# Twelve expert blocks taken from the first ten batches, placed beside the routing of the last six, in a kernel of cross attention and eight experts

### Which function is being tuned?

```python
def xcond(enc, dec, src_len, p_t, W_a, W_c):       # dec = layernorm(x)
    mask = (idx < max(p_t - 16, 0)) | (idx > min(p_t + 16, src_len))
    score = where(mask, -1e9, einsum('nqh,hk,nlk->nql', dec, W_a, enc))
    align = softmax(score) * exp(-(idx - p_t) ** 2 / 128)
    context = einsum('nql,nlh->nqh', align, enc)
    return tanh(concatenate([context, dec]) @ W_c.T)

def ffn(x, w12, w3, gate_w):                        # x = layernorm(x)
    top_scores, top_idx = top_k(einsum('btd,ed->bte', x, gate_w), 2)
    probs = softmax(top_scores)                     # 0 for the six other experts
    h1, h2 = split(x @ w12[e].T)                    # 2 x 512, for each expert e
    y = sum over e of probs[e] * ((silu(h1) * h2) @ w3[e].T)
    return y

x = x + xcond(ctx_1024, layernorm(x), lenS2, condB, W_a, W_c)
x = x + ffn(layernorm(x), w12, w3, gate_w)
```

### What does the change do?

The groups in which batches are routed become eight pairs (before, six pairs and four single batches). After the fifth pair is counted, VectorE makes an early table of twelve blocks that are already full; they are loaded and go through the experts while the last batches are routed. The second table has the remaining 59 blocks, less what the first has taken. Gates are computed with a tanh of half the score gap where they were an exp and a reciprocal. The product of silu and the second half is written over silu's buffer. Weight pieces loaded late are three over the x buffers and one over the attention weights; before, four. All engines' loops over blocks are unrolled in full. GpSimd places the last scatters between the first adds.

The core of the diff:

```diff
-LATEP = 4
-EARLYP = PIECES - LATEP
+LATEP = WE // PC
+MIDP = PIECES - LATEP - 1
+COUNTED = 4
+EARLY = 12
-GROUPS = [[b, b + 1] for b in range(0, NB - 4, 2)] + [[b] for b in range(NB - 4, NB)]
+GROUPS = [[b, b + 1] for b in range(0, NB, 2)]
...
# SyncE
+            def load_block(b):
+                if b == 0:
+                    sp.wait_ge(s_etab, 3)
+                    for i in range(XR):
+                        past_b = GROUPS[COUNTED][-1] - i
+                        sp.wait_ge(s_scat[past_b % XR], scattered(past_b))
+                    sp.wait_ge(s_t, after(NB - 3))
+                if b == EARLY:
+                    sp.wait_ge(s_tab, 1)
+                r = sp.value_load(entry(b, 0), min_val=0, max_val=NE * CAP)
+                if b == EARLY:
+                    sp.wait_ge(s_fill, 16 * (NE + 2))
+                sp.wait_ge(s_meta, room(b, XB))
+                sp.dma_start(xb[:, b % XB, :], xs[ds(r, P), :]).then_inc(s_xb[b % XB], 16)
...
+                if s == NB - 1:
+                    for b in range(XB):
+                        load_block(b)
+                    sp.wait_ge(s_v, after(NB - 1))
+                    load_piece(MIDP)
                 store(s - 1)
-            sp.wait_ge(s_o, after(NB - 1))
-            for q in range(EARLYP, PIECES):
-                load_piece(q)
-            fill(sp, range(NE // 2))
-            sp.wait_ge(s_tab, 1)
+            for b in range(XB, EARLY):
+                load_block(b)
+            for i in range(XR):
+                sp.wait_ge(s_scat[i], scattered(NB - XR + i))
+                sp.wait_ge(s_res[i], landed_x(NB - XR + i))
+            for q in range(MIDP + 1, PIECES):
+                load_piece(q)
+            fill(sp, range(NE))
+            for b in range(EARLY, NBLK):
+                load_block(b)
...
# GpSimd
+            last = NB - 4
+            scatter_tile(last, 0)
+            power(NB)
+            scatter_tile(last, 1)
+            scatter_tile(last + 1, 0)
+            add(0)
+            scatter_tile(last + 1, 1)
+            add(1)
+            scatter_tile(last + 2, 0)
+            add(2)
+            scatter_tile(last + 2, 1)
+            scatter_tile(last + 3, 0)
+            add(3)
+            scatter_tile(last + 3, 1)
+            for k in range(4, NBLK):
+                add(k)
...
# ScalarE
+            high(MIDP)
+            residual(NB - 1)
+            silu(0)
+            new_rows(NB - 1)
+            round_x(1)
+            for i in range(2, NBLK + 2):
+                j, k = i - 1, i - 2
+                if exists(i):
+                    round_x(i)
+                round_hidden(k)
+                if exists(j):
+                    silu(j)
+                scale_y(k)
+                if i == 3:
+                    gates(NG - 1)
+                if i == EARLY - 2:
+                    high(MIDP + 1)
...
# VectorE, in stage one's step NB - 1 and behind it (two of some eighty lines each)
+                if a == NB - 1:
+                    normalise(0)
+                    keep_meta(0)
...
+            normalise(1)
+            add_residual(NB - 1)
+            new_statistics(NB - 1)
+            low(MIDP)
+            gated(0)
+            row_slots(g - 1)
+            rest_of_x(1)
+            row_numbers(g - 1)
...
# TensorE
+                    if a == NB - 1:
+                        turn_x(0)
...
+            pe.wait_ge(s_etab, 3)
+            pe.reg_load(at_w12, entry(0, 2))
+            pe.wait_ge(s_wlo, MIDP)
+            hidden(0)
+            next_weights(1)
+            number(NG - 2)
+            new_rows(NB - 1)
+            turn_x(1)
+            router(NB - 1)
+            pe.wait_ge(s_wlo, MIDP + 1)
+            for i in range(2, NBLK + 2):
+                j, k = i - 1, i - 2
                 if exists(i):
+                    turn_x(i)
+                turn_hidden(k)
                 if exists(j):
-                    if isinstance(j, int) and j == 0:
+                    if j == EARLY:
                         pe.wait_ge(s_wlo, PIECES)
+                    hidden(j)
+                if i == 4:
+                    number(NG - 1)
+                output(k)
+                next_weights(i)
```

More of the change, by code:

```diff
@@ L58 @@
 OUTSIDE = 2.0 ** 60
-CREDIT = 4
-U = 4
+XB = 4
+COUNTED = 4
+EARLY = 12
 XR = 8
@@ L222, in build @@
             last = sb("last", [P, NB])
+            gw = sb("gw", [P, DC, NE])
+            sc = sb("sc", [P, RT, NE])
+            rt = sb("rt", [P, RT, NE])
+            rk = sb("rk", [P, RT, NE])
+            epast = sb("epast", [1, EARLY, NE], BF16)
+            eprod = sb("eprod", [1, EARLY, NE], BF16)
+            egt = sb("egt", [1, NE - 1, READY // P], BF16)
+            eeb = sb("eeb", [1, EARLY])
+            erow = sb("erow", [1, EARLY])
+            assert nc.sbuf_base <= after_wall
+        with ExitStack() as one:
+            sb = place(one)
+            sb("all_parts", [P, WALL])
+            bias = sb("bias", [P, NB, L])
+            part = sb("part", [P, P])
+            sb("between", [P, 100])
+            hT = sb("hT", [P, 2, QT, DC, P])
+            wc = sb("wc", [P, 2 * DC, D])
+            vg = sb("vg", [L, 2, D])
+            assert phase2_end <= nc.sbuf_base
+            with ExitStack() as table:
+                sb = place(table)
+                past = sb("past", [1, NBLK, NE], BF16)
+                prod = sb("prod", [1, NBLK, NE], BF16)
+                gt = sb("gt", [1, NE, TOK // P], BF16)
+                eb = sb("eb", [1, NBLK])
+                rowb = sb("rowb", [1, NBLK])
+                table_end = nc.sbuf_base
+            sb = place(one)
+            th = sb("th", [P, QT, D])
+            h2T = sb("h2T", [P, QT, DC, P])
+            assert table_end <= nc.sbuf_base
             pcol = sb("pcol", [P, 1])
@@ L244, in build @@
             dm = sb("dm", [P, RT])
[L245 to L249, removed]
+            half = sb("half", [P, RT])
             oh = sb("oh", [P, 2, RT, NE])
@@ L254, in build @@
             cnt = sb("cnt", [1, NE])
-            j128 = sb("j128", [1, TOK // P])
+            ecnt = sb("ecnt", [1, NE])
+            j128 = sb("j128", [1, TOK // P + 1])
+            full = sb("full", [1, NE])
+            fend = sb("fend", [1, NE])
+            fskip = sb("fskip", [1, NE])
+            taken = sb("taken", [1, NE + 1])
+            used = sb("used", [1, NE + 1])
+            used0 = sb("used0", [1, 1])
             nblk = sb("nblk", [1, NE])
@@ L300, in build @@
         s_fill = sem("s_fill")
-        s_xb = [sem(f"s_xb{i}") for i in range(U)]
+        s_xb = [sem(f"s_xb{i}") for i in range(XB)]
         s_add = sem("s_add")
-        s_settle_pool = sem("s_settle_pool")
         s_iota = sem("s_iota")
@@ L376, in build @@
         s_yb = sem("s_yb")
-        R_OPS, Q_OPS = 11, 4
+        R_OPS, Q_OPS = 11, 2
         block = ctx.enter_context(nc.Block())
[L381 to L386, removed]
         def exists(n):
[L389 to L400, removed]
+            return 0 <= n < NBLK
         def entry(b, column):
-            return tab[0:1, ds(b, 1), column:column + 1].rearrange("a b c -> a (b c)")
+            return tab[0:1, b:b + 1, column:column + 1].rearrange("a b c -> a (b c)")
         def fill(engine, experts):
@@ new lines, in power, with add @@
+            def power(s):
+                lo, hi = (0 if here(s + 1) else 2), (4 if here(s - 1) else 2)
+                pool.wait_ge(s_ve, after(s + 1))
+                pool.tensor_tensor(rstd[:, s % RR, lo:hi], ve[:, lo:hi], mhalf[:, lo:hi], ALU.pow).then_inc(s_rstd, 1)
+            def add(k):
+                if k == 0:
+                    pool.wait_ge(s_fill, 32)
+                    for i in range(XR):
+                        past_b = GROUPS[COUNTED][-1] - i
+                        pool.wait_ge(s_res[past_b % XR], landed_x(past_b))
+                if k == EARLY:
+                    for i in range(XR):
+                        pool.wait_ge(s_res[i], landed_x(NB - XR + i))
+                pool.wait_ge(s_yb, after(k))
+                pool.wait_ge(s_add, 16 * k)
+                pool.indirect_dma_start(out_d, bass.IndirectOffsetOnAxis(ap=meta[:, k % XB, NE:NE + 1].bitcast(I32), axis=0),
+                                        yb[:, k % 2, :], None, compute_op=ALU.add).then_inc(s_add, 16)
@@ L548, in step @@
+            for s in range(-1, NB):
+                if s >= 4:
+                    scatter_tile(s - 4, 0)
+                power(s)
                 if s == -1:
                     rest()
[L550 to L571, removed]
+                if s >= 4:
+                    scatter_tile(s - 4, 1)
+            last = NB - 4
[7 more added lines that the diff above has]
+            scatter_tile(last + 2, 0)
@@ L627, in step @@
                     high(q)
-                g = group_ending(s - 2)
-                if g is not None:
-                    nt = QT * len(GROUPS[g])
-                    act.wait_ge(s_dm, after(g))
```

(197 more changed lines are left out.)

664 lines of the change are left out of this document (342 added, 322 removed).

### What did one profiled run look like?

The page is one execution under the profiler, slowest core; times in us unless marked ns, Lnnn a source line. Parts: engine busy times, 40 slices in busy tenths (PEclk is TensorE's granted clock), DMA queues, the critical chain, the costliest instruction groups (busy, mean ns, idle before and its releaser), DMA issues.

```text
span 524.5 us, 11930 instructions
## 1 busy us (share of the span) xinstructions
PE 478.0 (91%) x2991; PEld 423.7 (81%) x2992; DVE 284.5 (54%) x966; ACT 217.7 (42%) x499; POOL 202.3 (39%) x175
## 2 busy tenths in 40 slices
PE   5999999999204999999999999999999999999993
PEld 5878899988203888888888888888888888888883
DVE  4898989889645444444444444444444444444441
ACT  2656666666321333433433433433433433433431
POOL 2114676776760223323323323323323323323323
PEclk9999999999655999999999999999999999999998
DMA  7746877853751233333333233233233233233222
GB/s 246 269 136 193 256 234 264 256 176 118 256 211 53 43 63 47 56 62 50 53 62 50 53 62 50 53 62 51 52 62 51 52 62 51 52 62 51 41 31 30
DMA packets 40165, 53.50 MB, mean 102 GB/s; under 512 B 5072, under 2 KB 34768, under 8 KB 40144
## 3 DMA queue, kind: packets, MB, share of 16 engines
q1 hardware_dynamic: 25712, 33.68, 21.2%
q0 software_dynamic: 13296, 18.23, 20.3%
q10 hardware_dynamic: 1136, 1.35, 0.7%
HBM read 29.44 MB, written 23.80 MB: 102 GB/s over the span
## 4 chain that ended last, share of the span: by engine, by line
DMA 48%; PE 18%; issue 13%; DVE 8%; ACT 7%; POOL 3%; POOLq 2%; SPq 0%; ACTq 0%
DMA out_rows<-yb,meta 46%; ACT yb L663 6%; PE psO L1023 3%; POOL expert_rows L526 2%; PE psO L1056 2%; PE psKV L982 2%; PE psSE L971 2%; DVE wall L703 2%; PE psR L1049 2%; PE psKV L1034 2%; PE psH L1097 2%; DMA leni<-length 1%; PE psXT L991 1%; PE psX2T L1029 1%; DVE x L756 1%
## 5 line engine op out<-in xcount | busy, mean ns | idle before, releaser
L1097 PE MATMUL psH<-wall,xt 128*128 x852 | 219.1, 406 | 0.0
L565 POOL DMA_INDIRECT out_rows<-yb,meta x71 | 112.9, 1590 | 252.6 <-ACT yb L663 183.7
L1097 PEld LDWEIGHTS psH<-wall,xt 128*128 128x128 f32 x852 | 156.5, 190 | 33.3
L1113 PEld LDWEIGHTS psY<-wall,ht 128*128 128x128 f32 x852 | 111.8, 188 | 7.6 <-issue 1.1
L1113 PE MATMUL psY<-wall,ht 128*128 x852 | 113.7, 282 | 0.9 <-ACT ht L653 0.9
L663 ACT ACTIVATE yb<-psY,meta 128x256 f32<-128x256 f32 x71 | 33.7, 475 | 171.6 <-DMA out_rows<-yb,meta 159.9
L949 DVE TENSOR_TENSOR hid<-sil,psH 128x512 f32<-128x512 f32 x71 | 48.8, 688 | 89.0 <-ACT sil L657 80.7
L937 DVE TENSOR_TENSOR xt<-psX,xt 128x256 fp32r<-128x256 f32 x71 | 30.2, 425 | 109.8 <-ACT xt L649 109.8
L526 POOL DMA_INDIRECT expert_rows<-x,idx x64 | 65.6, 1025 | 28.6 <-issue 15.4
L657 ACT ACTIVATE sil<-psH 128x512 f32<-128x512 f32 x71 | 42.5, 598 | 46.9 <-PE psH L1097 46.9
L943 DVE TENSOR_TENSOR ht<-psHH,ht 128x512 fp32r<-128x512 f32 x71 | 48.7, 685 | 4.3 <-ACT ht L653 4.2
(11 more groups left out here) (141 smaller groups left out, 474.3 us busy)
## 6 DMA issues: line engine op xcount, KB each, us to landing
wall<-w_experts SPq DMA_DIRECT2D x24, 512.0 KB, 5.5
xb<-expert_rows SPq DMA_DIRECT2D x71, 136.0 KB, 2.1
out_rows<-x SPq DMA_DIRECT2D x16, 256.0 KB, 2.2
x<-x_in SPq DMA_DIRECT2D x15, 256.0 KB, 4.1
cx<-context SPq DMA_DIRECT2D x16, 120.0 KB, 3.1
out_rows<-yb,meta POOLq DMA_INDIRECT x71, 3.8
expert_rows<-x,idx POOLq DMA_INDIRECT x64, 3.2
expert_rows<-tail SPq DMA_DIRECT2D x5, 136.0 KB
```

Source lines behind the costliest of these rows:

```text
L565: pool.indirect_dma_start(out_d, bass.IndirectOffsetOnAxis(ap=meta[:, uk, NE:NE + 1].bitcast(I32), axis=0), yb[:, uk % 2, :], None, comput ...
L1097: mm = pe.matmul(dst[:, :], xt2[:, uj % 2, xpart, c, :], wall[:, ds(w + ((2 * c + wpart) * PC + half * FH), FH)], start=n == 0, stop=n == ...
L1113: mm = pe.matmul(psY[:, uk % 2, 0:D], ht2[:, hpart, c, :], wall[:, ds(w + (W2OFF + wpart * PC + c * D), D)], start=n == 0, stop=n == 3 * F ...
```

### How fast was the old version?

| | before |
|---|---|
| time, median of 3 (us) | 525.74 |
| the profiled execution's own time (us) | 526.3 |
| its span (us) | 524.5 |
| mean granted TensorE clock | 0.964 |
| PE, PEld busy | 91%, 81% |
| DVE, ACT, POOL busy | 54%, 42%, 39% |
| DMA, mean | 102 GB/s |
| instructions executed | 11930 |

### Faster or slower?

Run time went down by 3.8%.

The changed kernel takes 506.12 us (median of 4 executions, 505.12 to 507.02) against 525.89 us for the kernel before; the ratio is 0.962 (95% interval 0.961 to 0.963). The profiled execution, the slowest of the four, has a span of 505.3 us where the kernel before had 524.5 us.

A forecast was written before the change was run, and what follows sets the result against it. TensorE was taken to bound the time where the change acts. About 34 us were to be had and 10 us given back: 525.7 - 34 + 10 = 502 us; predicted 501 us, range 494 to 512 us.

The forecast's parts named there:

- 29.6 us of idle TensorE between the stages: From 120 to 180 us TensorE is idle 29.6 of 60 us, a hole that the twelve early blocks would cover.
- 4 us of half clock: TensorE after the hole, granted clock 0.52: 3 us less from 160 to 170 us, about 1 us where the clock falls.
- the first load: New wait: the first block's load stands behind the early table, about 4 us given back.
- the last residual rows: New wait: the last residual rows against half a block of matmuls, 2 us given back.
- the filling of the pipeline: New wait: filling the expert pipeline, silu and product, 2 us given back.
- The three waits: First block's load, last residual rows and filling the expert pipeline, put at about 4, 2 and 2 us.
- The term that was mis-sized: Table operations, weights, scatters and adds sharing VectorE, GpSimd and the DMA queues: 2 us given back.
- The warning on the other side: Scatters among the output adds, or late unrolled instructions, stretch 71 blocks by 0.5 us: about 537 us; slower 0.05.
- Unrolling: Loops over blocks: not expected to matter, as TensorE's busy slices show no loop cost.

### Why was the prediction right, and where it was not?

**The main cause.** The time fell from 525.9 to 506.1 us because expert blocks run on TensorE while the last batches are routed and scattered, where it stood idle before: from 120 to 180 us it is busy 55.7 us after and 30.4 us before, and its granted clock in that stretch is 0.94 where it was 0.72. Without those blocks, but with all loops written out and the batches routed in pairs, the kernel took 525.5 us, so about 19 us are theirs. Three smaller parts of the change (gates by tanh, the product over silu's buffer, which weight pieces load late) were not run apart; but stage one reaches 128 us at the same place with and without them, and a block takes 4.90 us in both. The Trainium skill, Perfetto Trace Analysis, section Optimization Strategy, says that where a kernel has several regimes, interleaving them can help; this case agrees, by those 19 us.

**What was to be had.** The prediction counted 29.6 us of idle TensorE between the stages and 4 us of half clock, and took 8 us back for the first load, the last residual rows and the filling of the pipeline, 26 us net. Measured at the fourth block, the expert stage is 27.5 us earlier. That step was right. Within it the parts were not all as told. The three waits, put at 4, 2 and 2 us, came out smaller: from 120 to 180 us TensorE is idle 4.3 us in all, of which the first block's rows cost 2.2 us. Half clock behind that wait was not in the sum and cost about 2.8 us: a granted clock of 0.66 from 130 to 140 us, where three groups of matmuls took 1.7, 2.1 and 4.3 us and take 1.0, 1.1 and 3.1 us at full clock. So the trace gives 34 less 7.1 us, 26.9 us, where the sum had 34 less 8: the net came out near because waits that were put too high met a loss of clock that was left out. Moving the first block's work later took its wait away and gained nothing (507.4 us), as TensorE then waited 2.1 us for a weight remainder.

**The term that was mis-sized.** For table operations, weights, scatters and adds that share VectorE, GpSimd and the DMA queues the prediction gave 2 us. They cost 9.1 us, all between the fourth and the fifteenth block, and this is why the time is 506 us and not the 501 us forecast (502 us by the sum): 7.1 us over the term, of which an expert stage 1.5 us earlier than counted and an end 0.9 us shorter than before took a part back. With the blocks numbered from 0, 2.6 us are lost at block 10: an add issued 0.9 us before 1.5 MB of late weights took 6.7 us to land (median 3.8 us), and ScalarE, which works in order, stood before it. 1.8 us are lost at block 12, where ScalarE waits 3.6 us for an add and a weight split of 1.05 us then stands in front of the rounding that TensorE waits for. 4.3 us are lost before block 14: a wait of 2.5 us for the last weight remainder, and matmuls at half clock behind it. With deeper rings, that is three buffers for the scaled rows where there were two and seven for the gates and row numbers where there were four, 3.7 us were lost; with the weights split one block sooner as well, 1.3 us. With the adds in two independent queues and the weights sooner, an add beside the weights still took 6.3 us, so the slow landing is not a queue of adds. An add of the changed kernel ahead of the weights, right behind four scatters, took 3.9 us, and no add of the kernel before took over 3.9 us. This speaks for contention with the late loads; no run moved them to show it. The Trainium skill, DMA: Bandwidth & Descriptors, section Issuing engines are not separate DMA queues, says that transfers of all issuing engines share the same 16 DMA engines and interleave. The trace agrees in that this add is GpSimd's and the transfers beside it, with a DMA share of 0.74 from 180 to 190 us, are SyncE's.

**The warning on the other side.** The strongest way to a slower kernel was that the adds into the output, close to TensorE's pace, would stretch every block. They did not: a block takes 4.90 us before and after. Yet the reading that they stand close was sound. The adds go in single file, each behind the one before, at 4.84 us when they run behind (with deeper rings, from the fifteenth to the last: 271.1 us for 56), against 4.90 us a block. A queue that is late is then won back by 0.06 us a block, that is, hardly. So it took a part of what TensorE won. With deeper rings and the weights sooner TensorE won back 7.8 of its 9.1 us; in that traced execution, which took 500.7 us, the stretch behind the last block's transposes grew from 19.5 to 20.6 us and the fourth block started 0.5 us later. With two queues of adds that stretch is 18.2 us. Splitting the weights sooner was worth nothing with one queue (506.3 us) and brought 504.0 us to 501.8 us with two.

**Unrolling.** Writing all loops over blocks out was expected not to matter, and it did not. Done alone in the kernel before it gave 525.7 us beside 526.4 us.

**What stays open.** The start of the fourth block varied from 148.1 to 151.1 us among kernels with the same work ahead of it. In the profiled executions with the earliest and the latest start the granted clock was 0.66 and then 1.00, against 0.66 and 0.66, in the two stretches from 130 to 140 and 140 to 150 us; what decides that was not tried. Four executions of the kernel with deeper rings and sooner weights took from 500.7 to 508.2 us, at mean clocks from 0.989 down to 0.979; only the fastest has a trace. How much of the adds' late start is due to the scatters put among the first four was not tried either.

### What carries over to other kernels?

A hole between two stages can be filled by finished work of the first one, and what it is worth can be read from the idle and half-clock time of the engine that binds. Here most of what was given back was lost where the late work of both stages met: an in-order engine that waits for a slow transfer passes the wait on to everything behind it, so look at buffer counts and at the order of late loads there. Before winning back the stalls of one limit, look for a serial chain (here one add after the other) whose pace is within a few per cent of it: a part of what is won on the engine alone ends in that queue.

### What did the runs show of the hardware?

- Behind TensorE waits of 2.2 us (before 131.0 us) and 2.5 us (before 205.3 us) among dense matmuls the granted clock was 0.66 from 130 to 140 us and from 205 to 210 us, so it had gone from 2.4 to 1.2 GHz for a part of them; twelve matmuls took 4.3 and 4.5 us where they take 3.1 us at full clock. But not each time: behind a wait of 2.2 us before 183.6 us it stayed at 1.00 over 180 to 200 us.
- TensorE busy for 100.00 of 100 us did not mean that it alone set the end: with the weights sooner GpSimd's adds waited for each other in 68.2 of 71.7 us of idle time in the same stretch (300 to 400 us), and the kernel ended with them.
- An indirect add of 128 rows issued 0.9 us before 1.5 MB of weight loads landed after 6.7 us, against a median of 3.8 us and at most 3.9 us in the kernel before.
